# Update of the residual and layer 1 as one stage by tokens, with layer 1's weights converted from f32 in every chunk

**Trace summary.** The page is one execution under the profiler, slowest core; times in us unless marked ns, Lnnn a source line. Parts: engine busy times, 40 slices in busy tenths (PEclk is TensorE's granted clock), DMA queues, the critical chain, the costliest instruction groups (busy, mean ns, idle before and its releaser), DMA issues.

```text
span 3532.9 us, 38859 instructions; the slowest of 8 cores (3506.9 to 3532.9 us)
## 1 busy us (share of the span) xinstructions
PE 2713.4 (77%) x12596; PEld 1241.7 (35%) x12596; DVE 1292.3 (37%) x1849; ACT 778.6 (22%) x1117; POOL 653.4 (18%) x808
## 2 busy tenths in 40 slices
PE   6798679888886778779887767875377786896877
PEld 6443234333332333334443323332233332332333
DVE  3311113588885212212221211224345425436151
ACT  1111000267665111111111111112131122121210
POOL 0041002222222333323333323322100000000000
PEclk9998889999988899989998888988688897997988
DMA  7989974577869888975678878756533352552533
GB/s 187 187 200 138 128 127 90 78 117 115 118 113 164 154 179 160 184 193 159 152 188 209 205 169 192 196 155 222 179 90 108 96 173 66 159 151 72 141 104 119
DMA packets 190929, 524.51 MB, mean 148 GB/s; under 512 B 54929, under 2 KB 63634, under 8 KB 173330
## 3 DMA queue, kind: packets, MB, share of 16 engines
q0 software_dynamic: 80560, 290.10, 45.0%
q1 hardware_dynamic: 110178, 231.94, 22.0%
HBM read 978.74 MB, written 202.11 MB: 334 GB/s over the span
## 4 chain that ended last, share of the span: by engine, by line
PE 49%; DMA 26%; DVE 12%; issue 6%; ACT 4%; POOL 2%; SPq 1%; another core or an unknown queue 0%; DVEq 0%; ACTq 0%; POOLq 0%
PE ps L1639 11%; PE ps L1690 6%; DMA xs<-x_slots 6%; DMA gu_sb<-wgu_bf,widx 6%; PE ps L1164 5%; PE ps L1191 5%; PE ps L1177 5%; DMA dn_sb<-wdn_bf,widx 4%; DMA shared<-so 3%; ACT expT L1053 3%; DMA xt<-xtok 2%; PE ps L661 2%; DVE rc L1072 2%; PE ps L655 2%; PE ps L1039 2%
## 5 line engine op out<-in xcount | busy, mean ns | idle before, releaser
L1164 PE MATMUL ps<-gu_sb,xT 128*128 128x512 bf16 x1248 | 330.6, 413 | 120.2 <-DMA gu_sb<-wgu_bf,widx 119.0
L1191 PE MATMUL ps<-dn_sb,hT 128*128 128x512 bf16 x1248 | 315.9, 399 | 52.6 <-DMA dn_sb<-wdn_bf,widx 51.4
L1053 ACT ACTIVATE expT<-ps,neg 128x1024 bf16<-128x1024 f32 (+1 forms) x320 | 299.1, 985 | 153.5 <-PE ps L1022 150.0
L1177 PE MATMUL ps<-gu_sb,xT 128*128 128x512 bf16 x1248 | 304.2, 388 | 0.0
L1639 PE MATMUL ps<-xnb_c,pool 128*128 128x512 bf16 x1024 | 236.1, 394 | 52.5 <-ACT gt L1717 22.4
L1264 DVE TENSOR_TENSOR h<-bc_a,ps 128x512 bf16<-128x512 f32 x78 | 53.6, 687 | 597.3 <-PE ps L1177 597.3
L1276 POOL DMA_INDIRECT gu_sb<-wgu_bf,widx x156 | 156.1, 1001 | 547.3 <-PE ps L1177 505.1
L1164 PEld LDWEIGHTS ps<-gu_sb,xT 128*128 128x128 bf16 x1248 | 127.1, 104 | 300.0 <-issue 179.6
L1039 PE MATMUL ps<-expT,V 128*128 128x512 bf16 (+3 forms) x640 | 184.7, 372 | 61.8 <-DVE ao L1076 42.7
L1072 DVE RECIPROCAL rc<-ps 64x512 f32<-64x512 f32 x64 | 214.6, 3353 | 46.4 <-PE ps L1039 45.5
L1690 PE MATMUL ps<-h,pool 128*128 128x512 bf16 x1024 | 226.9, 385 | 5.3 <-DVE bc_c L1575 4.0
(11 more groups left out here) (242 smaller groups left out, 3428.0 us busy)
## 6 DMA issues: line engine op xcount, KB each, us to landing
pool<-wl SPq DMA_DIRECT2D x384, 256.0 KB, 2.6
wgu_bf<-wgu POOLq DMA_DIRECT2D x48, 1024.0 KB, 13.7
wdn_bf<-wdn POOLq DMA_DIRECT2D x24, 1024.0 KB, 14.1
xs<-x_slots SPq DMA_DIRECT2D x78, 256.0 KB, 6.6
y_slots<-y SPq DMA_DIRECT2D x39, 512.0 KB, 6.4
wgu_bf<-wgu POOLq DMA_DIRECT2D x32, 512.0 KB, 9.7
wl<-w POOLq DMA_DIRECT2D x64, 256.0 KB, 8.4
y_part<-y SPq DMA_DIRECT2D x23, 512.0 KB, 6.3
```

What stands on the lines that cost most here:

```text
L1053: a.activation(t.expT[g % NE][:, 0:w], t.sc[g % 2][:, 0:w], AF.Exp, bias=t.neg10[:], scale=SCALE).then_inc(s["s_ex"], 1)
L1164: last = te.matmul(t.pb[n % 2], t.xT[j % 2][:, kc, :], t.gu_sb[c][:, 0, kc, :], start=(kc == 0), stop=(kc == 7))
L1177: last = te.matmul(t.pb[2 + n % 2], t.xT[j % 2][:, kc, :], t.gu_sb[c][:, 1, kc, :], start=(kc == 0), stop=(kc == 7))
L1191: last = te.matmul(t.pb[6 + hf], t.hT[m % 2][:, mt, :], t.dn_sb[c][:, mt, hf * 512:(hf + 1) * 512], start=(c == 0 and mt == 0), stop=(c == ...
```

**Timings so far.**

- time, median of 3 runs: 3500.55 us
- the profiled execution: 3534.49 us, span of its slowest core 3532.9 us
- busy share of the span: PE 77%, DVE 37%, ACT 22%, POOL 18%
- shares of the chain that ended last: PE 49%, DMA 26%, DVE 12%, issue 6%
- DMA: 524.51 MB moved, mean 148 GB/s

**Reference program.**

```python
# layer 0
xn = layernorm(x)
a  = causal_attention(xn)                 # 16 heads, [2048, 1024], before its output weight
f  = experts_top2(xn) + shared_expert(xn) # eight experts, two for each token
x1 = x + (a @ W_o) * silu(f)              # the "update"
# layer 1
xn = layernorm(x1)
xt = layernorm(xn) * ln_w + ln_b
xp = xt shifted by one token
K  = (xt*mk + xp*(1-mk)) @ Wk.T
V  = (xt*mv + xp*(1-mv)) @ Wv.T
R  = sigmoid((xt*mr + xp*(1-mr)) @ Wr.T)
S[t] = S[t-1] * decay + K[t]
s  = xn + (R * (S*first + K) * V) @ Wo.T
g  = silu(relu(xn @ W1 + b1) @ W2 + b2)   # W1 1024x4096, W2 4096x1024
out = x1 + s * g
```

**Patch.** The update and layer 1 become one stage with tokens on partitions for the residual. The update of chunk ci + 1 is put between the matmuls of chunk ci, in two halves; its layer norms are computed by tokens with bn_stats, and TensorE turns the two normalized forms. The products with Wo and W2 come out by tokens, and the output is stored by tokens in halves. K, V and R are computed in turns, one block of 128 features of each, with scan and products by block as they come. The table of bf16 weights in DRAM is gone, and with it its 96 transfers in the experts' second pass: each of the 448 weight tiles of the stage (112 for each chunk, W_o among them twice) is loaded from f32 with conversion on GpSimd's queue into a pool of twelve tiles, 256 KB each after conversion. Eleven tiles, the first chunk of x and of the attention are loaded during the last steps of the experts. The gathers of the experts' outputs, the loads of x and of the shared expert and the stores are on the same queue, between the weights. The diff, cut to its core:

```diff
--- before.py
+++ after.py
-NPOOL = 6
+NPOOL = 12
...
-    d["wo"] = _fm(ins["L0_attn_W_o"])
+    d["wo"] = np.ascontiguousarray(ins["L0_attn_W_o"].reshape(8, 128, 8, 128))
...
+    d["wo1"] = np.ascontiguousarray(ins["L1_attn_Wo"].T.reshape(8, 128, 8, 128))
+    d["w2"] = np.ascontiguousarray(
+        ins["L1_ffn_W2"].reshape(16, 2, 128, 2, 512).transpose(3, 0, 2, 1, 4)).reshape(32, 128, 8, 128)
     d["l1vecs"] = np.stack([_vec(ins[k]) for k in
...
-def wsrc(aps, i):
-    for name, n in (("w1", 32), ("wk", 8), ("wv", 8), ("wr", 8), ("wo1", 8), ("w2", 32)):
-        if i < n:
-            return aps[name][i]
-        i -= n
...
-        elif j >= NST:
-            for k in range(3):
-                if i < 96:
-                    if i >= 6:
-                        g.wait_ge(s[f"wc{i % 6}"], 16 * (i // 6))
-                    g.dma_start(out=dram["wl1"][i], in_=wsrc(aps, i)).then_inc(s[f"wc{i % 6}"], 16)
-                    i += 1
+        elif NT - 19 <= j < NT - 19 + N_EARLY:
+            load_weight(g, t, s, aps, j - (NT - 19))
...
+        if j == NT - 20:
+            sp.dma_start(out=t.l1vecs[:], in_=aps["l1vecs"]).then_inc(s["l1c"], 16)
+            sp.dma_start(out=t.b1[:], in_=aps["b1"]).then_inc(s["l1c"], 16)
+            sp.dma_start(out=t.atile[:], in_=dram["aout"][:, :, qs(0)]).then_inc(s["l1c"], 16)
+        if NT - 5 <= j < NT - 1:
+            it = j - (NT - 5)
+            sp.dma_start(out=t.x1[0][:, it, :], in_=xtok[it]).then_inc(s["l1c"], 16)
...
+N_EARLY = 11
+EARLY_LOADS = 16 * 7
+H_FREE = 20
+BANK_T = (0, 1, 4, 5, 2, 3, 6, 7)
...
+def split(ci):
+    return (16, 24) if ci == 0 else (8, 20)
+def weight_stream():
+    out = [("wo", 0, k) for k in range(16)]
+    for ci in range(NTC):
+        a, b = split(ci)
+        out += [("w1", ci, k) for k in range(a)]
+        out += [(kind, ci, k) for k in range(8) for kind in ("wk", "wv", "wr")]
+        if ci + 1 < NTC:
+            out += [("wo", ci + 1, k) for k in range(8)]
+        out += [("w1", ci, k) for k in range(a, b)]
+        if ci + 1 < NTC:
+            out += [("wo", ci + 1, k) for k in range(8, 16)]
+        out += [("w1", ci, k) for k in range(b, 32)]
+        out += [("wo1", ci, k) for k in range(8)]
+        out += [("w2", ci, k) for k in range(32)]
+    return out
+STREAM = weight_stream()
+PLACE = {w: n for n, w in enumerate(STREAM)}
...
+def load_weight(g, t, s, aps, n):
+    kind, ci, k = STREAM[n]
+    if n >= NPOOL:
+        weight_used(g, s, n - NPOOL)
+    src = aps[kind][k % 8 if kind == "wo" else k]
+    g.dma_start(out=t.pool[n % NPOOL][:], in_=src).then_inc(s[f"pw{n % NPOOL}"], 16)
...
+def pe_update(te, t, s, ci, pair):
+    if pair == 0:
+        te.wait_ge(*((s["l1c"], EARLY_LOADS) if ci == 0 else (s["at"], 16 * ci)))
+    w = [weight(te, t, s, "wo", ci, 8 * pair + ic)[:].rearrange("p a b -> p (a b)") for ic in range(8)]
+    for it in (2 * pair, 2 * pair + 1):
         if it >= 2:
+            te.wait_ge(s["v_um"], 8 * ci + 2 * (it - 1))
+        elif ci == 0:
+            te.wait_ge(s["d_y"], 2 * NT)
+            te.wait_ge(s["a_hT"], N_STEP)
+        elif it == 0:
+            te.wait_ge(s["a_h"], 32 * (ci - 1) + split(ci - 1)[0])
+        else:
+            te.wait_ge(s["v_sv"], 8 * ci)
+        for hf in range(2):
+            ps = t.pb[4 * (it % 2) + hf]
+            for ic in range(8):
+                last = te.matmul(ps, t.atile[:, ic, ks(it)], w[ic][:, half(hf)],
+                                 start=(ic == 0), stop=(ic == 7))
+            last.then_inc(s["p_uo"], 1)
+def pe_turned(te, t, s, ci):
+    for it in range(4):
+        te.wait_ge(s["a_xb"], 4 * ci + it + 1)
         if it >= 2:
+            te.wait_ge(s["a_xe"], 4 * ci + it - 1)
+        elif ci > 0:
+            te.wait_ge(s["a_sg"], 8 * ci)
+        ps = t.pb[6 + it % 2].bitcast(BF16)
+        for kc in range(8):
+            last = te.transpose(ps[:, ks(kc)], t.xn_bf[:, it, ks(kc)], t.eye_bf[:])
+        last.then_inc(s["p_tb"], 1)
+    te.wait_ge(s["v_xt"], 4 * ci + 4)
     for kc in range(8):
+        if kc in (4, 5) and ci > 0:
+            te.wait_ge(s["a_h"], 32 * ci)
+        if kc >= 6:
+            te.wait_ge(s["a_xe"], 4 * ci + kc - 3)
+        for it in range(4):
+            last = te.transpose(t.pb[BANK_T[kc]][:, ks(it)], t.xt_tok[:, it, ks(kc)], t.eye[:])
+        last.then_inc(s["p_tf"], 1)
...
+def pe_out(te, t, s, ci):
+    w = [weight(te, t, s, "wo1", ci, kc)[:].rearrange("p a b -> p (a b)") for kc in range(8)]
+    te.wait_ge(s["v_rk"], 8 * ci + 8)
+    for n in range(8):
+        it, hf = n // 2, n % 2
+        if n >= 2:
+            te.wait_ge(s["a_y"], 8 * ci + n - 1)
+        elif ci + 1 < NTC:
+            te.wait_ge(s["a_xk"], 8 * (ci + 1) + 3 + n)
+        for kc in range(8):
+            last = te.matmul(t.pb[4 + hf], t.rkv[:, kc, ks(it)], w[kc][:, half(hf)],
+                             start=(kc == 0), stop=(kc == 7))
+        last.then_inc(s["p_y"], 1)
+    for hf in range(2):
+        if hf == 0:
+            te.wait_ge(s["a_h"], 32 * ci + 32)
+            if ci + 1 < NTC:
+                te.wait_ge(s["a_xk"], 8 * (ci + 1) + 6)
+        else:
+            te.wait_ge(s["a_y"], 8 * ci + 8)
+            if ci + 1 < NTC:
+                te.wait_ge(s["a_xk"], 8 * (ci + 1) + 8)
+        for k in range(16):
+            w2 = weight(te, t, s, "w2", ci, 16 * hf + k)[:].rearrange("p a b -> p (a b)")
+            for i in range(2):
+                ic = 2 * k + i
+                for it in range(4):
+                    last = te.matmul(t.pb[4 * hf + it], t.h1[:, ic, ks(it)], w2[:, half(i)],
+                                     start=(ic == 0), stop=(ic == 31))
+            last.then_inc(s["p_w2"], 1)
+def pe_l1(te, t, s):
+    pe_update(te, t, s, 0, 0)
+    pe_update(te, t, s, 0, 1)
+    pe_turned(te, t, s, 0)
+    for ci in range(NTC):
+        a, b = split(ci)
+        more = ci + 1 < NTC
+        pe_w1(te, t, s, ci, 0, a)
+        pe_kvr(te, t, s, ci)
+        if more:
+            pe_update(te, t, s, ci + 1, 0)
+        pe_w1(te, t, s, ci, a, b)
+        if more:
+            pe_update(te, t, s, ci + 1, 1)
+        pe_w1(te, t, s, ci, b, 32)
+        if more:
+            pe_turned(te, t, s, ci + 1)
+        pe_out(te, t, s, ci)
...
+def dve_update(v, t, s, ci, it):
+    b, p, m = it % 2, ci % 2, 4 * ci + it
+    x = t.x1[p]
+    v.wait_ge(s["a_su"], m + 1)
+    for hf in range(2):
+        v.wait_ge(s["p_uo"], 2 * m + hf + 1)
+        v.tensor_mul(t.yb[b][:, half(hf)], t.yb[b][:, half(hf)],
+                     t.pb[4 * (it % 2) + hf]).then_inc(s["v_um"], 1)
+    v.wait_ge(s["v_um"], 2 * m + 2)
+    if ci > 0:
+        v.wait_ge(s["xu"], 64 * ci)
+    v.tensor_add(x[:, it, :], x[:, it, :], t.yb[b][:]).then_inc(s["v_x1"], 1)
+    v.wait_ge(s["v_x1"], m + 1)
+    for hf in range(2):
+        last = v.bn_stats(out=t.st1[b][:, hf, :], in_=x[:, it, half(hf)])
+    last.then_inc(s["v_st"], 1)
+    v.wait_ge(s["v_st"], 16 + m + 1)
+    v.bn_aggr(out=t.mv1[p][:, it, :], in_=t.st1[b][:]).then_inc(s["v_mv"], 1)
...
+def dve_kvr(v, t, s, ci):
+    for oc in range(8):
+        n = 8 * ci + oc
+        S, sk, K, V = t.S[oc % 2], t.sk[oc % 2], t.pb[2 + oc % 2], t.pb[4 + oc % 2]
+        v.wait_ge(s["p_k"], n + 1)
+        if n >= 2:
+            v.wait_ge(s["v_cs"], n - 1)
+            v.wait_ge(s["v_sk"], n - 1)
+        v.tensor_tensor_scan(S[:], t.decay[:, oc:oc + 1].broadcast_to([128, TC]), K,
+                             t.carry_s[:, oc:oc + 1], ALU.mult, ALU.add).then_inc(s["v_sc"], 1)
+        if oc >= 1:
+            dve_receive(v, t, s, ci, oc - 1)
+        v.wait_ge(s["v_sc"], n + 1)
+        v.tensor_copy(t.carry_s[:, oc:oc + 1], S[:, TC - 1:TC]).then_inc(s["v_cs"], 1)
+        if n >= 2:
+            v.wait_ge(s["v_rk"], n - 1)
+        v.scalar_tensor_tensor(sk[:], S[:], t.first[:, oc:oc + 1], K,
+                               ALU.mult, ALU.add).then_inc(s["v_sk"], 1)
+        v.wait_ge(s["p_v1"], n + 1)
+        v.wait_ge(s["v_sk"], n + 1)
+        v.tensor_mul(sk[:], sk[:], V).then_inc(s["v_sv"], 1)
+    dve_receive(v, t, s, ci, 7)
...
+def load_tokens(g, t, s, xtok, dram, ci):
+    g.wait_ge(s["p_uo"], 8 * ci)
+    g.dma_start(out=t.atile[:], in_=dram["aout"][:, :, qs(ci)]).then_inc(s["at"], 16)
+    if ci >= 2:
+        g.wait_ge(s["out"], 128 * (ci - 1))
+    for it in range(4):
+        g.dma_start(out=t.x1[ci % 2][:, it, :], in_=xtok[4 * ci + it]).then_inc(s["xu"], 16)
+def load_outputs(g, t, s, dram, ci, pair):
+    for m in (4 * ci + 2 * pair, 4 * ci + 2 * pair + 1):
+        for k in range(2):
+            gather_y(g, t, s, dram, m, k)
+        load_sh(g, t, s, dram, m)
...
+def pool_l1(g, t, s, aps, xtok, out, dram):
+    wait_experts(g, s)
+    load_outputs(g, t, s, dram, 0, 0)
+    load_weight(g, t, s, aps, N_EARLY)
+    load_outputs(g, t, s, dram, 0, 1)
+    for n in range(NPOOL, len(STREAM)):
+        load_weight(g, t, s, aps, n)
+        kind, ci, k = STREAM[n]
+        if (kind, ci, k) == ("w1", 0, 12):
```

(269 more changed lines are left out.)

477 lines of the change are left out of this document (95 added, 382 removed).

**Effect.** The edit saved 7.9% of the run time.

The changed kernel takes 3224.12 us (median); against runs of the kernel before on the same chip the ratio is 0.9209, with a 95% interval from 0.9182 to 0.9236. It is faster by 7.9%. Some executions of every kernel show a lower granted clock on one die and take some per cent longer; the ratios and the ranges of times here leave these out.

What follows compares the result with a forecast made beforehand. The prediction took DMA to become the bound of the stage after the experts, at 960 us. From 3500 us it subtracted 220 for that stage and 30 for the experts' second pass: 3250 us, range 3160 to 3385.

Steps and rivals of the forecast that it cites:

- The stage shrinks by 220 us: Update and layer 1 after the experts: from about 1183 us to 960 us, a gain of 220 us.
- waits and tail: Stage after the experts: some 50 us in TensorE's sum of about 900 us.
- the term of 65: Start of the stage: 65 us until the first chunk's update and norm are through, in TensorE's sum of about 900 us.
- DMA becomes the bound: Stage after the experts: weights need 710 to 890 us of all DMA engines, other transfers 150 us; 960 us taken.
- some 35 us in which they idle: Start and end of the stage: DMA engines idle for some 35 us, added to their 860 to 1040 us.
- the first term: Stage after the experts: 860 to 1040 us of DMA work, for 114 MB of weights written and about 44 MB of other transfers.
- The experts' second pass gains 30 us: Experts' second pass: 25 MB of conversion go away, mostly beside matmuls; 30 us allowed as a guess.
- the 195 us of DMA capacity: Experts' second pass: the 25 MB of conversion that go away, at 129 GB/s, mostly beside matmuls.
- The strongest way to slower: Stage: GpSimd's queue starves the pool; conversions at 95 GB/s, stage 1200 + 150 us, kernel about 3640 us; slower: chance 0.04.

**Why the prediction was right.**

The prediction said 3250 us, within 3160 to 3385, and the kernel took 3224.12 us. The main cause is the fusion: TensorE's waits for other engines are filled with the update's matmuls and end with the new order. The stage after the experts took 1183.5 us before and 969.4 us after, in the profiled executions. In it TensorE's waits for other engines fell from 274 us to 42. Its waits for the update's products on VectorE, for the scan's products and for the norm's rows, 187.4 us in sum, are gone. Its waits for DMA rose from 34 to 132 us, which takes back part of this. And its busy time fell from 849.2 to 780.7 us, which the prediction did not set apart: the matmuls that sum up for the norms and turn the tiles add up to 76 us in the rows of before and to 31 after, since the norms are now computed by tokens on VectorE.

Point by point:

- *The stage shrinks by 220 us.* It shrank by 214. For TensorE alone the prediction had 900 us: 744 for 3328 matmuls at 224 ns, 40 for transposes, 65 until the first chunk's update and norm are through, 50 of waits and tail. With weights read from a bf16 table instead of being converted, the fused stage took 900.3 us. So the sum was right, and its terms nearly so. TensorE was busy for 772.0 us in that run, against 784. The start took 82.5 us there (92 in the changed kernel), but TensorE was busy for 27.8 us of it with matmuls and transposes that the sum counts already, so the term of 65 measured 54.7. That leaves 73.6 us of other waits and tail, against 50.
- *DMA becomes the bound, and conversion keeps the stage at 960 us.* The number is right, the way to it in part by luck. The prediction had 860 to 1040 us of work for all DMA engines and some 35 us in which they idle. By the profile's share, 0.87 of 969.4 us, they were busy for about 843 us and idle for 126, so the first term was too large and the second too small. Conversion does lengthen the stage: it is 69.1 us longer than with the table read. But in the last chunk, with no update, gathers or token loads beside it, TensorE was busy for 96% of the time while its weights were converted as well, at a DMA share of 0.88; so conversion alone keeps up with the matmuls there. The first three chunks, at a share of 0.91 to 0.93, have other transfers and the update's need of eight tiles of W_o at once beside it, and no run separates these two. Of TensorE's waits for weights half remain without any conversion, 72.1 of 146.6 us. Of these, 36.3 us lie in the start, and the other 35.8 us within the 50 us that the prediction had for waits and tail. Whether a larger pool or other turns would end them was not tried.
- *The experts' second pass gains 30 us, as a guess.* This term was too small: it gained 74.4 us, from 595.0 to 520.6. With 104 conversions put back into it, it took 607.8 us. The prediction supposed that the 195 us of DMA capacity lay mostly beside matmuls. But TensorE waited 126.5 us in this pass for loads of tokens and gathers of weights, and without the conversions 65.2: these 61 us are most of the gain. The gather of an expert's second weight (dn_sb) landed 7.3 us after its issue before and 2.1 us after, in the median. The other 13 us are the clock: it rose from 0.89 to 0.94, and the same 2393 matmuls took 452.3 us in place of 465.6. Whether the gathers were late because they stood behind conversions on GpSimd's queue or because the DMA engines had no time for them is open; the waits for token loads, which come by SyncE's queue, rose with the conversions too (39.3 us without, 55.6 with), so that queue's order is not the whole of it.
- *The strongest way to slower, a pool starved by GpSimd's single queue so that the kernel takes 3640 us,* did not come. Moving the loads of x, the shared expert's rows, the attention and the stores to SyncE's queue gave 0.9156 of the time before, against 0.9205 on the same chip without it: 15 us of 3221. So their place on the queue costs something, but little.

The two halves of the change can be told apart. Weights converted in every chunk, without the fusion, took 0.9827 of the time before: 85.9 us less in the second pass, 29.4 us more in the update and layer 1, where a chunk had room for it. In the fused stage there is less room: conversion costs 69.1 us there, and the end of the table gives back 78.5 us in the second pass (599.1 to 520.6). So with the fusion, the end of the table is worth about 9 us by the profiled cores (10 by the means of all eight: 90 given back, 80 paid), which is within the scatter of the executions. The gain of the whole change is the fusion's, with its norms by tokens and its larger pool, about 283 us of the stage with the table kept (1183.5 to 900.3), and the exchange of the table for conversions is near even.

In sum, the two sections gained 288.5 us by the profiled executions (74.4 and 214.1), where the prediction had 250; by the medians the kernel gained 276 us (3500.55 to 3224.12). The step that was off is the size of the second pass's term.

**What to carry to other kernels.**

Look for the stage in which one engine waits for others, and for a neighbour whose matmuls depend on nothing there and can be laid between: here a chunk with the next chunk's update in it took 231 to 236 us, where a chunk without it had taken 234. Cost a transfer "in the background" by the waits for DMA that the stretch already has: here 25 MB of conversions beside a pass in which TensorE waited for loads and gathers were paid with 74 us, at a mean DMA share of 0.76 that seemed to leave room. A conversion moved from one stretch to another is paid where it goes to, so sum the DMA share of that stretch first.
